# Product blocks, the place of the later layers, and picked rows instead of rows fetched by SyncE, in a DLRM tower

## The edit

`SECOND` lists the pairs of tiles whose second table is picked: seven of eight pairs instead of four. SyncE's fetching of rows is gone, with its buffers. The products of a tile are cut into six blocks (`BLOCKS`) instead of four; two are still done in the tile's own last chunks, and four in the next tile's first four. A tile's extra blocks are transposed and multiplied at the end of the next tile's step instead of its middle, and its ReLU and second layer follow in the step after that. The first four pairs of weight blocks are split before the first chunk, where two were, and the second picked table is split in tile 1 and not in tile 2. The order in the last tile is written anew. The helpers of the layers take the tile as `tile` instead of `prev` (that part of the diff is left out).

```diff
--- before.py
+++ after.py
-SECOND = [2, 4, 6, 7]
+SECOND = [1, 2, 3, 4, 5, 6, 7]
...
-BURSTS = 4
-SIDE_TILES = [3, 5, 7, 9, 11, 13]
-SIDE = PICKED_AT - 1
-SIDE_BUFFERS = 2
-SIDE_IDS_AT_ONCE = 16
+BLOCKS = [6, 6, 5, 5, 5, 5]
+assert sum(BLOCKS) == P // 4
 TABLE_AFTER = 7
+TABLE_SPLIT_AFTER = (1, 3)
 W_AHEAD = 4
...
+EARLY = 4
 def weights_after(q):
 
-    return {NQ - 2: [LATE - 2], NQ - 1: [LATE - 1]}.get(q, range(2 * q + 2, 2 * q + 4))
+    return {4: [LATE - 2], 5: [], 6: [LATE - 1]}.get(q, range(EARLY + 2 * q, EARLY + 2 * q + 2))
...
-    tables = picked_in(pair)
+    tables = picked_in(pair)[::-1]
...
@@ -289,6 +282,9 @@
                 sp.dma_start(w_raw[:, 2 * j:2 * j + 2, :], weights[j].rearrange("p (k n) -> p k n", k=2)
                              ).then_inc(w_loaded[j], 16)
 
+            def load_first_pick_ids():
+                sp.dma_start(pick_ids_sb[1][:, :], pick_ids[1, 0].partition_broadcast(P)).then_inc(pick_ids_loaded[1], 16)
             def load_table(k):
                 sp.dma_start(table_raw[k][:, :, :], picked_tables[k].rearrange("p (b d) -> p b d", b=ROW_BLOCKS)
                              ).then_inc(table_loaded[k], 16)
@@ -298,30 +294,14 @@
             for j in range(W_PAIRS):
                 load_weights(j)
                 if j == TABLE_AFTER:
+                    load_first_pick_ids()
                     load_table(1)
             sp.dma_start(b2_sb[:, :], b2.partition_broadcast(P)).then_inc(small_loaded, 16)
             sp.dma_start(w3_sb[:, :], w3.partition_broadcast(P)).then_inc(small_loaded, 16)
 
             sp.dma_start(dense_sb[:, :], dense[:, :]).then_inc(dense_loaded, 16)
 
-            def fetch_side_rows(i):
-                if i >= SIDE_BUFFERS:
-                    sp.wait_ge(transposed, tile_of(SIDE_TILES[i - SIDE_BUFFERS]).chunks(NQ - 1))
-                for at in range(0, P, SIDE_IDS_AT_ONCE):
-                    numbers = side_ids_sb[i:i + 1, at:at + SIDE_IDS_AT_ONCE]
-                    loads, found = nc.values_load_multi_w_load_instructions(
-                        numbers, engines=[mybir.EngineType.SP])
-                    for p, row in enumerate(found):
-                        sp.dma_start(side_rows[i % SIDE_BUFFERS][at + p:at + p + 1, :], tables[SIDE][bass.ds(row, 1), :]
-                                     ).then_inc(side_loaded[i], 16)
             load_table(0)
-            sp.dma_start(side_ids_sb[:, :], side_ids[:, :]).then_inc(side_ids_loaded, 16)
-            sp.wait_ge(side_ids_loaded, 16)
-            for i in range(len(SIDE_TILES)):
-                fetch_side_rows(i)
             sp.wait_ge(y_ready, TILES)
             sp.dma_start(out[:, :], y[:, :]).then_inc(stored, 16)
             sp.wait_ge(stored, 16)
...
@@ -347,7 +327,7 @@
                     if n >= 1:
 
                         pool.wait_ge(transposed, tile.chunks(q) - NQ)
-                    for f in gathers_of(tile.t, q):
+                    for f in rows_of(tile.t, q):
                         nc.gpsimd.indirect_dma_start(
                             rows[:, f, :], None, tables[f],
                             bass.IndirectOffsetOnAxis(
...
+                act.wait_ge(h1_transposed, tile.t + 1)
+                act.wait_ge(acc_ready, tile.t + 1)
                 nc.scalar.copy(second_hi[:, :], misc[:, :]).then_inc(h1T_hi_ready, 1)
 
             def step(tile, prev, n):
                 if tile is None:
-                    extras_hi(prev, n)
-                    relu1(prev, n)
-                    h1_hi(prev, n)
+                    relu1(tile_of(n - 2))
+                    h1_hi(tile_of(n - 2))
+                    extras_hi(prev)
+                    relu1(prev)
+                    h1_hi(prev)
                     return
+                done = tile_of(n - 2) if n >= 2 else None
                 if n == 0:
-                    load_pick_ids(0, 1)
-                    split_weights(0)
-                    split_weights(1)
+                    for j in range(EARLY):
+                        split_weights(j)
                 for q in range(NQ):
-                    if prev is not None and q == NQ - 1:
-                        h1_hi(prev, n)
+                    if done is not None and q == 1:
+                        relu1(done)
                     embedding_hi(tile, q)
-                    if prev is not None and q == 4:
-                        extras_hi(prev, n)
-                    if prev is not None and q == 5:
-                        relu1(prev, n)
+                    if n == TILES - 1 and q == NQ - 2:
+                        extras_hi(prev)
+                    if done is not None and q == 0:
+                        extras_hi(done)
+                    if done is not None and q == 2:
+                        h1_hi(done)
                     if picks_taken_after(tile, q):
                         pick_halves_hi(tile.pair)
                     if n == 0:
@@ -448,7 +432,7 @@
                             split_table(1)
                     for j in late_weights_after(n, q):
                         split_weights(j)
-                    if n == 2 and q == 3:
+                    if (n, q) == TABLE_SPLIT_AFTER:
                         split_table(0)
                     if q == NQ - 1 and tile.t + 1 < TILES and (tile.t == 0 or tile.parity == 1):
 
...
@@ -584,30 +568,37 @@
 
             def step(tile, prev, n):
                 if tile is None:
-                    last_layers(tile_of(prev.t - 1))
-                    products_by_sample(prev, n)
-                    extras(prev, n)
-                    extras_lo(prev, n)
-                    h1_lo(prev, n)
+                    h1_lo(tile_of(n - 2))
+                    last_layers(tile_of(n - 2))
+                    products_by_sample(prev)
+                    extras(prev)
+                    extras_lo(prev)
+                    h1_lo(prev)
                     last_layers(prev)
                     return
+                done = tile_of(n - 2) if n >= 2 else None
                 if n == 0:
-                    split_weights(0)
-                    split_weights(1)
+                    for j in range(EARLY):
+                        split_weights(j)
                 for q in range(NQ - 1):
-                    if prev is not None and q == 3:
-                        products_by_sample(prev, n)
-                        extras(prev, n)
+                    if prev is not None and q == 5:
+                        products_by_sample(prev)
+                        extras(prev)
                     embedding_lo(tile, q)
-                    if prev is not None and q == 4:
-                        extras_lo(prev, n)
+                    if done is not None and q == 0:
+                        extras_lo(done)
+                    if n == TILES - 1 and q == NQ - 2:
+                        extras_lo(prev)
+                    if done is not None and q == 2:
+                        h1_lo(done)
                     embedding_raw(tile, q)
                     if q == 0 and tile.parity == 1 or picks_taken_after(tile, q):
                         pick_raw(tile)
                     if picks_taken_after(tile, q):
                         pick_halves_lo(tile.pair)
-                    if n >= 2 and q == 0:
-                        last_layers(tile_of(n - 2))
+                    if done is not None and q == 4:
+                        last_layers(done)
                     if n == 0:
                         for j in weights_after(q):
                             split_weights(j)
@@ -615,7 +606,7 @@
                             split_table(1)
                     for j in late_weights_after(n, q):
                         split_weights(j)
-                    if n == 2 and q == 3:
+                    if (n, q) == TABLE_SPLIT_AFTER:
                         split_table(0)
                     for pair, k, part, count in hots_in(tile, q):
                         make_hot(pair, k, part, count)
...
                     pick_raw(tile)
-                if prev is not None:
-                    h1_lo(prev, n)
                 embedding_lo(tile, q)
                 if picks_taken_after(tile, q):
                     pick_halves_lo(tile.pair)
...
             def transpose_rows(tile, q):
-                if gathers_of(tile.t, q):
+                if rows_of(tile.t, q):
                     pe.wait_ge(gathered[q], 16 * gathers_until(tile.t, q))
-                if q == NQ - 1 and tile.t in SIDE_TILES:
-                    pe.wait_ge(side_loaded[SIDE_TILES.index(tile.t)], 16 * P)
                 if tile.t >= 1 or q >= 2:
 
                     pe.wait_ge(lo_ready, tile.chunks(q) - 2)
                     pe.wait_ge(raw_ready, tile.chunks(q) - 2)
                 for a, f in enumerate(rows_of(tile.t, q)):
-                    by_side = f == SIDE and tile.t in SIDE_TILES
-                    of = side_rows[SIDE_TILES.index(tile.t) % SIDE_BUFFERS][:, :] if by_side else rows[:, f, :]
```

(163 more changed lines are left out.)

25 lines of the change are left out of this document (10 added, 15 removed).

## The program it belongs to

```python
e = jnp.stack([tbl_0[ids[:, 0]], ..., tbl_26[ids[:, 26]]], axis=1)      # (2048, 27, 128)
interactions = jnp.einsum('bfd,bgd->bfg', e, e)
flat = interactions[:, TRIU_I, TRIU_J]                                   # 351 pairs, k=1
z = jnp.concatenate([e.reshape(2048, -1), flat], axis=1)
h = jnp.concatenate([z, dense_ctx], axis=1)                              # (2048, 3823)
h = jnp.maximum(h @ W_top1 + b_top1, 0.0)                                # (2048, 512)
h = jnp.maximum(h @ W_top2 + b_top2, 0.0)                                # (2048, 256)
y = h @ W_top3                                                           # (2048, 1)
```

## The kernel as it stood

| what | before |
|---|---|
| time, median of 3 runs | 540.62 us (539.72 to 540.98) |
| the profiled execution's own time | 537.51 us |
| its span | 535.9 us |
| TensorE matmul busy | 504.4 us (94%), 6,440 instructions |
| TensorE weight load busy | 414.2 us (77%) |
| VectorE busy | 264.1 us (49%) |
| ScalarE busy | 120.5 us (22%) |
| GpSimd busy | 381.7 us (71%), 402 gathers |
| TensorE busy from 400 to 450 us | 49.89 of 50 us |
| TensorE's waits for gathered rows | 22.9 us, 10 times, the longest 13.5 us |
| GpSimd's waits for TensorE's transposes | 1.8 us, 6 times |
| chain that ended last | PE 81%, GpSimd 11%, issue 4%, DMA 3% |
| granted clock of TensorE | 0.997 |

### One profiled run, no edit

How to read it: one execution, slowest core, us unless ns; L and a number is a source line. 1 busy time by engine, 2 the same in 40 slices (tenths; PEclk the granted TensorE clock), 3 DMA queues, 4 the chain that set the end, 5 groups by cost and what they waited for, 6 DMA issues and landing times.

```text
span 535.9 us, 16901 instructions
## 1 busy us (share of the span) xinstructions
PE 504.4 (94%) x6440; PEld 414.2 (77%) x6440; DVE 264.1 (49%) x524; ACT 120.5 (22%) x215; POOL 381.7 (71%) x409
## 2 busy tenths in 40 slices
PE   0688999999999999999999999999999999999985
PEld 0566887778878888888888888788887888888874
DVE  2686644546354463536535452544636265354431
ACT  3894221211112111111211111121112112111111
POOL 5777777777777777777777777777777777777700
PEclk9999999999999999999999999999999999999999
DMA  7786232222222222222222223222232222222100
GB/s 265 234 263 196 54 76 56 53 57 57 62 58 56 53 56 77 56 54 57 56 63 57 57 54 74 57 56 54 57 76 54 56 57 53 53 55 57 51 7 2
DMA packets 19676, 39.47 MB, mean 74 GB/s; under 512 B 8038, under 2 KB 10860, under 8 KB 19596
## 3 DMA queue, kind: packets, MB, share of 16 engines
q0 software_dynamic: 12864, 26.37, 18.7%
q1 hardware_dynamic: 5004, 10.45, 5.9%
q10 hardware_dynamic: 1728, 1.57, 1.6%
HBM read 38.36 MB, written 0.01 MB: 72 GB/s over the span
## 4 chain that ended last, share of the span: by engine, by line
PE 81%; POOL 11%; issue 4%; DMA 3%; ACT 0%; DVE 0%; POOLq 0%; DVEq 0%
PE acc L657 18%; PE acc L661 18%; PE acc L658 18%; POOL rows L351 11%; PE trans L653 9%; PE gram L726 8%; DMA rows<-table,ids_sb 2%; PE picks L675 2%; PE picks L676 2%; PE misc L657 1%; PE misc L764 1%; PE misc L661 1%; PE misc L658 1%; PE misc L742 1%; DMA ids_sb<-ids 1%
## 5 line engine op out<-in xcount | busy, mean ns | idle before, releaser
L351 POOL DMA_INDIRECT rows<-table,ids_sb x402 | 380.9, 948 | 125.8 <-issue 120.4
L657 PE MATMUL acc<-w_hi,emb_hi 128*128 128x512 f32 x408 | 172.4, 423 | 0.0
L533 DVE TENSOR_TENSOR emb_lo<-trans,emb_hi 128x512 fp32r<-128x512 f32 (+2 forms) x112 | 71.8, 641 | 188.4 <-ACT emb_hi L402 188.4
L658 PE MATMUL acc<-w_lo,emb_hi 128*128 128x512 f32 x408 | 161.9, 397 | 2.0 <-issue 2.0
L661 PE MATMUL acc<-w_hi,emb_lo 128*128 128x512 f32 x408 | 162.3, 398 | 0.0
L402 ACT CAST emb_hi<-trans 128x512 fp32r<-128x512 f32 (+2 forms) x112 | 61.5, 550 | 338.7 <-PE trans L653 331.4
L661 PEld LDWEIGHTS acc<-w_hi,emb_lo 128*128 128x128 f32 x408 | 77.3, 189 | 19.1
L658 PEld LDWEIGHTS acc<-w_lo,emb_hi 128*128 128x128 f32 x408 | 77.9, 191 | 16.1 <-issue 2.4
L653 PE MATMUL trans<-ident,rows 128*128 128x128 f32 x402 | 66.6, 286 | 23.5 <-DMA rows<-table,ids_sb 22.9
L657 PEld LDWEIGHTS acc<-w_hi,emb_hi 128*128 128x128 f32 x408 | 77.7, 190 | 13.5
L524 DVE COPY embT<-trans 128x512 f32<-128x512 f32 (+2 forms) x112 | 72.6, 648 | 12.5 <-PE trans L653 12.5
(11 more groups left out here) (63 smaller groups left out, 341.3 us busy)
## 6 DMA issues: line engine op xcount, KB each, us to landing
side_rows<-table SPq DMA_DIRECT2D x768, 0.5 KB
w_raw<-weights SPq DMA_DIRECT2D x16, 512.0 KB, 4.9
rows<-table,ids_sb POOLq DMA_INDIRECT x402
pick_ids_sb<-pick_ids ACTq DMA_DIRECT2D x12, 128.0 KB, 3.6
table_raw<-picked SPq DMA_DIRECT2D x2, 512.0 KB, 6.9
ids_sb<-ids SPq DMA_DIRECT2D x1, 195.0 KB, 4.1
b_sb<-b SPq DMA_DIRECT2D x1, 128.0 KB, 5.5
w_sb<-w SPq DMA_DIRECT2D x1, 128.0 KB, 6.6
```

The lines of the kernel that those rows point to most:

```text
L351: nc.gpsimd.indirect_dma_start(rows[:, f, :], None, tables[f], bass.IndirectOffsetOnAxis(ap=ids_sb[:, tile.t * GATHERS + f:tile.t * GATHER ...
L533: nc.vector.tensor_tensor(emb_lo[b][:, :width], trans[b][:, :width], emb_hi[b][:, :width].bitcast(F32), ALU.subtract).then_inc(lo_ready, 1)
L657: nc.tensor.matmul(into, hi, weight_hi, start=first, stop=False)
L658: nc.tensor.matmul(into, hi, weight_lo, start=False, stop=False)
```

## A guess before measuring

The prediction took TensorE to bound the kernel where the change acts, GpSimd close behind. Its terms, -1.25 + 3.8 - 0.5 + 1 + 0.9 - 0.5 = +3.4 us, gave 544.0 us, 8 in 10 between 539.3 and 548.0.

## On the chip

Run time stayed within half a per cent, up by 0.49%.

| kernel | median, us | ratio to before (95% interval) |
|---|---|---|
| before | 539.75 (538.18 to 540.98, 6 runs) | |
| changed | 542.21 (541.66 to 543.98, 6 runs) | 1.0049 (1.0029 to 1.0069) |

The changed kernel is slower by 542.21 - 539.75 = 2.5 us, a small difference, but its interval lies above 1. The profiled execution of before took 537.51 us, less than any of its six timed runs, so its trace shows about 2 us less than a typical run; the profiled execution of the changed kernel took 541.66 us.

What follows compares the result with a forecast made beforehand.

Steps and rivals of the forecast that it cites:

- GpSimd gets no shorter and has one gather less before tile 3, -1.25 us: GpSimd's gathers: the number stays 402, with one less before tile 3 (in tile 2), so 1.25 us earlier there.
- 48 more picks matmuls cost 3.8 us behind tile 3, transposes give 0.5 back: TensorE: three more pairs' picks take 5.8 us, 3.8 behind the gather-set stretch; six transposes less return about 0.5 us.
- Two more entries into blocks in each tile, net 1 us: TensorE, 16 tiles: two more changeovers each cost up to 3 us; smaller blocks may drain instruction supply less; counted 1 us.
- Later layers relieve no wait, and only 0.9 us of blocks moves behind the last gather-bound landing: TensorE: it has almost no waits for later layers to relieve; two blocks more of tile 2 behind the landing cost 0.9 us.
- The 2.05 us stall in the last tile may go, net -0.5 us: Last tile: the instruction-issue stall may go, but fewer rows are left to cover VectorE's transpose; counted -0.5 us.
- The strongest way to the other side: Every tile: shorter product blocks remove small stalls, last tile loses 2.05 us, about -0.35 us a tile: 538.5 us; faster 0.20.

## Review

### Why the prediction was right in its total and only partly in its terms

The prediction was 544.0 us with a range of 539.3 to 548.0; 542.21 us were measured. It forecast a loss of 3.4 us, nearly all of it by the picks, with the new order of TensorE's work nearly neutral. Seen from the new order this holds: there the picks in place of SyncE's fetches cost 2.3 us (539.94 to 542.21). Seen from the kernel before it fails: there the same picks gained 4.05 us. That the total came out so near is luck in good part, since the prediction had no term for what the two parts do to each other, for the cost of SyncE's fetches or for the first loads.

**The main cause.** Neither part of the change loses by itself; the two together do.

| | SyncE's fetches kept | all picks |
|---|---|---|
| old order of TensorE's work | 539.8 (before) | 535.84; 534.38 with the new first loads |
| new order, new first loads | 539.94 | 542.21 (changed) |

The new order is a tile's layers one tile later, six product blocks instead of four, and the last tile arranged for that. Once all the picks are there, it costs 542.21 - 534.38 = 7.8 us, and this eats the 4.05 us that the picks gained and the 1.5 us of the first loads. With SyncE's fetches kept, order and first loads together cost nothing; if the first loads are worth 1.5 us there too, which no run shows, the order costs 1.6 us there. Most of the 7.8 us is the place of the layers together with the last tile, not the number of blocks: with four blocks in the new order the kernel took 541.85 us, still 7.5 us more.

Why the two do not add up is shown only in part. In either order the added picks make tiles 5 and 9 together 3.4 us longer. In the old order the ten other tiles from 3 to 14 got 2.8 us shorter at the same time, and the product blocks of all twelve took 36.8 instead of 38.7 us; in the new order the ten others did not gain (0.2 us longer), and the blocks were short already. In the last tile of the old order the picks also took away most of a stall for instructions (2.4 us before, 0.75 after); the new order has no such stall with or without them.

Where the order's cost lies, by the traces of the kernel with all but the order and of the changed kernel (spans 532.9 and 539.9 us, so 7.0 of the 7.8 us):

- Up to tile 3 the new order is 1.6 us ahead. By then it has left undone one second layer with its transposes of h1 (1.9 us) and 32 more product instructions (0.3 us).
- The twelve tiles from 3 to 14 take 4.85 us longer. Short blocks are free of stalls (0.47 us for every block of 40), which gives back 0.8 us, but with the entries they cost more than four long ones: with four blocks in the new order these tiles took 3.0 us less. Here belong 24 more entries into a block of about 0.1 us, and 2.4 us in which weight loads waited for VectorE. VectorE's transpose of the products now stands in front of the `emb_lo` of chunk 5, and starts only when the sixth block ends.
- Tile 15 and the end take 44.4 instead of 40.7 us. TensorE's twelve second-layer matmuls of tile 13 stand there (1.5 us) and its transposes of h1 (0.4 us). Taking them out up to tile 3, where TensorE waits for gathers, gave back only a part: 1.6 us here, 0.7 us with four blocks in the new order. The other 1.8 us, and 0.6 us more for the old order's stall that is gone, are the 32 product instructions, entries into blocks and a wait for VectorE, 1.05 us, as two features' matmuls instead of four are left to cover its 1.9 us transpose.

The late `emb_lo` in tile 8 of the changed kernel, in the timelines of VectorE and of the weight loads:

```profile
291.66 1.95 DVE L528 STREAM_TRANSPOSE prod<-gram 128x864 f32<-128x864 f32 x1 [0.97 <-PE gram L710]
...
293.97 0.69 DVE L517 TENSOR_TENSOR emb_lo<-trans,emb_hi 128x512 fp32r<-128x512 f32 x1
```

```profile
294.71 0.19 PEld L642 LDWEIGHTS acc<-w_hi,emb_hi 128*128 128x128 f32 x1 [0.37 <-DVE emb_lo L517]
```

VectorE waits 0.97 us for the last products, transposes for 1.95, and the `emb_lo` that TensorE needs ends at 294.66; the weight load starts at 294.71.

**Point by point.**

- *GpSimd gets no shorter and has one gather less before tile 3, -1.25 us.* Right: 402 gathers and 1.25 us from one to the next in every trace. With the picks alone tile 4 began at 148.68 us, with SyncE's rows by one DMA for each fetch at 149.91 us, where the first gather had been 0.3 us later.
- *48 more picks matmuls cost 3.8 us behind tile 3, transposes give 0.5 back.* The matmuls were sized right: tiles 5 and 9 grew by 3.4 us together in either order, and in the new order the twelve tiles grew by 3.6. As the price of leaving SyncE's fetches the term holds in the new order (2.3 us) and fails in the old, in sign too: there the kernel got 4.05 us faster, so some 7.5 us were saved beside the picks' 3.4. One part is the silent step that SyncE's fetches cost nothing because nobody waits for them: with one DMA in place of each 128 the kernel took 537.39 us, 2.4 us less, with TensorE's work unchanged. A second is the last tile's stalls for instructions, 2.4 and 2.7 us in the two traces of the old order with fewer picks, 0.75 and 0.62 us in the two with all picks. They shrink because the count at which the next 256 instructions are due falls elsewhere in the runs of products. With about 1 us of the gather less, some 2 us stay unexplained.
- *Two more entries into blocks in each tile, net 1 us.* Near: 0.4 us by the medians, within the noise. It is the balance of 3.0 us lost in twelve tiles and 2.3 us gained before and behind them.
- *Later layers relieve no wait, and only 0.9 us of blocks moves behind the last gather-bound landing.* That the order is nearly free came out with SyncE's fetches kept (539.94 against 539.89 us), with the first loads' gain in it; with all picks it was the large error, 7.8 us. The move was counted for the blocks and forgotten for the second layer and the transposes of h1 (1.9 us), and what the new places do to VectorE's order was not counted at all.
- *The 2.05 us stall in the last tile may go, net -0.5 us.* It went, but most of it goes with the picks alone too. Tile 15 and the end took 3.7 us more than in the old order with all picks, 1.9 us of it the layers of tile 13.
- *The first loads* had no term. They are worth 1.5 us in the old order; in the new one, putting the load of pick ids back on ScalarE's queue cost 2.8 us (545.0 us).
- *The strongest way to the other side*, shorter blocks that remove small stalls for 0.35 us a tile: the stalls are there and are removed (0.8 us in twelve tiles against the old order with all picks, 2.9 us against the kernel before, and the last tile's), but entries and VectorE's lateness eat it.

**What stays open.** One trace was taken of each kernel, and that of before is about 2 us faster than its usual run, so where the 2.4 us of SyncE's small DMAs lie cannot be read from it; product blocks are not the place, as they took 38.2 us without the DMAs. Late layers and last tile were not separated by a run, only by stages of the traces. Why the new order costs 7.8 us with all the picks and next to nothing with SyncE's fetches is open beyond what is said above, and so is what the small stalls inside blocks of 64 are: they do not lie at the counts where the next 256 instructions are due.

### What to carry to other kernels

A change with several parts is to be priced from both sides: here the picks gained 4 us in the old order and lost 2 us in the new one, and a sum of terms that are each priced alone can't show that. Before moving work of a pipeline one step later, ask what bounds the step that it leaves and the one that it joins: work taken out of a front that waits for gathers gives back only a part of its time, and costs all of it in a tail that TensorE bounds. A remedy for a disturbance (short blocks against stalls in the supply of instructions) should be tried without the other changes, since it can cost as much as it saves. And transfers that no instruction waits for are not free until a run without them says so.

### What the runs showed of the hardware

- 768 DMAs of 512 bytes, each 0.22 us of issue on SyncE and waited for by nobody on the critical path, cost 2.4 us of 540 (537.39 against 539.76 us).
- A run of 64 product instructions of 27 columns took 0.67 us undisturbed and up to 1.3 us; runs of 40 took 0.46 or 0.47 us every time. Entering such a run costs about 0.1 us beyond the matmul before it.
- TensorE's instructions arrive in packets of 16 KB, one for each 256 (51 packets, 13,074 instructions in the trace before). Where two long runs of products used up 256 instructions in 1.2 us, TensorE stood still until 1.3 to 1.6 us after the next packet had landed: 2.05 and 2.31 us in two kernels, 0.75 and 0.62 us in two others with the same order, in which the packets' bounds fall elsewhere in the runs because of the picks.
- A load of 128 KB issued on another queue in the same instant as the first ids made GpSimd wait 2.0 to 3.6 us instead of 1.1 to 1.2 for ids of 13 KB; moving that load alone made it 2.0 instead of 1.2.
- In the run with SyncE's fetches in the new order the granted clock was 0.85 in a stretch of 5 us in which TensorE was busy for only 2.81 us, and 0.81 in the next 5 us, when it was busy throughout; it was 1.00 in the stretches before and after. So part of each stretch ran at 1.2 instead of 2.4 GHz.
